# Attention steps regrouped by the tiling of TensorE's array, with K and Q projected into score banks

**Profiler page.** The page is one execution under the profiler, slowest core; times in us unless marked ns, Lnnn a source line. Parts: engine busy times, 40 slices in busy tenths (PEclk is TensorE's granted clock), DMA queues, the critical chain, the costliest instruction groups (busy, mean ns, idle before and its releaser), DMA issues.

```text
span 458.8 us, 9597 instructions
## 1 busy us (share of the span) xinstructions
PE 427.3 (93%) x2769; PEld 310.2 (68%) x2769; DVE 330.8 (72%) x1125; ACT 303.5 (66%) x814; POOL 252.8 (55%) x375
## 2 busy tenths in 40 slices
PE   2899978979999999999999999999999999899996
PEld 1586756756666786676777767667786676569784
DVE  6797678998988738997875599787838998533321
ACT  1475575867878737787786378787728787842553
POOL 4272526967767544775775278676646767700000
PEclk9999997999999999999999999999999999999999
DMA  6971060000010000001000000100000000000611
GB/s 186 244 225 52 20 211 1 1 0 2 1 47 2 0 3 1 3 1 49 1 0 1 0 0 1 46 1 0 0 1 0 1 0 1 1 1 10 174 46 46
DMA packets 24081, 15.85 MB, mean 35 GB/s; under 512 B 7086, under 2 KB 20844, under 8 KB 24044
## 3 DMA queue, kind: packets, MB, share of 16 engines
q1 hardware_dynamic: 24044, 15.44, 11.8%
HBM read 12.29 MB, written 1.05 MB: 29 GB/s over the span
## 4 chain that ended last, share of the span: by engine, by line
PE 69%; DVE 19%; issue 6%; ACT 2%; DVEq 1%; DMA 1%; POOL 0%
PE bank L957 12%; PE bank L941 11%; PE bank L927 10%; PE bank L805 7%; PE bank L966 7%; DVE x_norm L573 5%; PE bank L843 5%; PE bank L807 4%; PE bank L806 4%; PE bank L854 4%; DVE prob L687 3%; DVE stats L560 2%; PE bank L836 2%; DVE probT L702 2%; PE bank L812 2%
## 5 line engine op out<-in xcount | busy, mean ns | idle before, releaser
L378 POOL TENSOR_TENSOR prob<-prob,row_rec 128x512 f32<-128x512 f32 (+3 forms) x256 | 175.8, 720 | 90.0 <-DVE row_rec L694 90.0
L493 ACT ACTIVATE prob<-prob,neg_max 128x512 f32<-128x512 f32 (+3 forms) x256 | 141.6, 558 | 13.4 <-DVE neg_max L687 13.4
L687 DVE CUSTOM_DVE_ANT_0 prob<-bank,mask 128x512 f32<-128x512 f32 (+3 forms) x256 | 113.9, 483 | 1.2
L941 PE MATMUL bank<-ident,prob 128*128 128x128 f32 x640 | 92.5, 275 | 5.0 <-DVE probT L702 4.4
L941 PEld LDWEIGHTS bank<-ident,prob 128*128 128x128 f32 x640 | 73.7, 140 | 19.1 <-issue 3.9
L702 DVE COPY probT<-bank 128x512 f32<-128x512 f32 (+1 forms) x96 | 57.6, 600 | 28.2 <-PE bank L941 28.0
L957 PE MATMUL bank<-probT,v_sb 128*64 128x256 f32 (+3 forms) x512 | 76.0, 439 | 1.8 <-issue 1.8
L502 ACT COPY probT<-bank 128x512 f32<-128x512 f32 (+1 forms) x96 | 49.0, 510 | 27.8 <-PE bank L941 26.5
L957 PEld LDWEIGHTS bank<-probT,v_sb 128*64 128x64 f32 x512 | 34.3, 136 | 47.7 <-issue 42.6
L341 POOL TENSOR_TENSOR st_rstd<-st_var,half_pow 128x4 f32<-128x4 f32 x24 | 24.4, 1017 | 59.1 <-DVE st_var L568 59.1
L481 ACT ACTIVATE k_hi<-bank,consts 128x512 fp32r<-128x512 f32 x32 | 22.0, 687 | 46.2 <-PE bank L807 46.2
(11 more groups left out here) (78 smaller groups left out, 664.6 us busy)
## 6 DMA issues: line engine op xcount, KB each, us to landing
w_sb<-in_L_ffn_w SPq DMA_DIRECT2D x32, 256.0 KB, 3.7
x_res<-in_L_attn_resid_stream SPq DMA_DIRECT2D x4, 256.0 KB, 3.7
xcur_hi<-xT_hi SPq DMA_DIRECT2D x4, 256.0 KB, 2.5
xcur_lo<-xT_lo SPq DMA_DIRECT2D x4, 256.0 KB, 2.6
out_x<-x_res SPq DMA_DIRECT2D x4, 256.0 KB, 2.4
probT<-in_L_attn_W_q SPq DMA_DIRECT2D x1, 512.0 KB, 8.2
probT<-in_L_attn_W_k SPq DMA_DIRECT2D x1, 512.0 KB, 9.1
probT<-in_L_attn_W_v SPq DMA_DIRECT2D x1, 512.0 KB, 7.0
```

Of the source, the lines that this page charges most:

```text
L378: pool.tensor_tensor(chunk, chunk, row_rec[:, p % 2, s:s + 1].broadcast_to([P, P * (qi + 1)]), ALU.mult).then_inc(prob_ready, 1)
L493: act.activation(chunk, chunk, ACT.Exp, bias=neg_max[:, p % 2, s:s + 1], scale=-1.0, accum_out=row_sum[:, p % 2, s:s + 1]).then_inc(exp_do ...
L687: dve.tensor_tensor_reduce(prob[:, p % 2, h, Q_AT[qi]:Q_AT[qi] + w], src, mask[:, S - w:S], -SCALE, BIG, ALU.add, ALU.min, neg_max[:, p % ...
L941: ins = pe.transpose(PT[k % 2][:, at + (qi - key) * P:at + (qi - key + 1) * P], prob[:, p % 2, h, Q_AT[qi] + key * P:Q_AT[qi] + (key + 1) ...
```

**Starting point.**

| what | value |
|---|---|
| time, median of three runs | 460.42 us |
| span of the profiled execution (the page lists no other time of it) | 458.8 us |
| busy: TensorE / its weight loads | 427.3 us (93%) / 310.2 us |
| busy: VectorE / ScalarE / GpSimd | 330.8 / 303.5 / 252.8 us |
| chain that ended last | PE 69%, DVE 19%, issue 6%, ACT 2% |
| in that chain: normalisation on DVE, lines 573 and 560 | 5% and 2% |
| busy in 200 to 240 us: PE / DVE / ACT / POOL | 39.46 / 32.65 / 32.19 / 27.97 us |
| busy in 60 to 100 us: PE / DVE / ACT / POOL | 33.74 / 35.78 / 27.38 / 25.76 us |
| granted TensorE clock there: 200 to 240 / 60 to 100 us | 1.00 / 0.91 |

**Task.**

```python
x = x + 0.5 * ffn(layernorm(x))
h = layernorm(layernorm(x)) * ln_w + ln_b          # [4, 512, 128]
q, k, v = (einsum('bsd,hde->bshe', h, W) + b for W, b in ((W_q, b_q), (W_k, b_k), (W_v, b_v)))
scores = einsum('bqhe,bkhe->bhqk', q, k) * 64 ** -0.5
pattern = softmax(where(causal, scores, -inf), axis=-1)
z = einsum('bhqk,bkhe->bqhe', pattern, v)
x = x + einsum('bqhe,hed->bqd', z, W_o) + b_o
x = x + 0.5 * ffn(layernorm(x))
```

**Modification.** Within a step the work of each engine is put in another order. TensorE does the row-tiled scores first (query tiles 1, 3, 2), then times-V, then all whole-array work: the scores of query tile 0, V, K, transposes, Q, transposes. K and Q no longer pass through `MISC`: they go into score banks 1 and 0 once those are read, with semaphores of their own. ScalarE and VectorE follow that order: all exponentials and maxima first, then the copies of K, Q and transposed probabilities. Both halves of the division by the row sums now run in the step that made the probabilities. The normalisation of the next feed-forward's input is moved to other places of VectorE's list. Arithmetic and the sizes of the matmuls stay.

```diff
+    QI_OF = (1, 3, 2, 0)
...
+        Q_BANK = SCORE[0]
+        K_BANK = SCORE[1]
...
             def step(b, p):
                 g = b * NP + p
-                if not first(b, p, 1):
-                    divide(g - 1, p + 1, 1)
-                if not last(b, p):
-                    first_keys(misc(b, p, "k"), (p + 1) % 2)
                 if first(b, p, PEELED) and p in (2, 4):
                     add_bo(p - 1)
                 divide(g, p, 0)
+                divide(g, p, 1)
+                if not last(b, p):
+                    first_keys(g * 2 + 3, (p + 1) % 2)
...
                 before_1 = not first(b, p, 1)
+                late_z = p == 2 and not first(b, p, NP)
+                for s in range(6):
+                    exp_chunk(g, p, s)
+                if not first(b, p, 2) and not late_z:
+                    evac_z(*before(b, p, 2))
+                exp_chunk(g, p, 6)
+                exp_chunk(g, p, 7)
                 if not last(b, p):
-                    qk_high(misc(b, p, "k"), k_hi, par, C_BK + nxt)
-                exp_chunk(g, p, 0)
-                exp_chunk(g, p, 1)
-                exp_chunk(g, p, 2)
-                if not last(b, p):
-                    qk_high(misc(b, p, "q"), q_hi, par, C_BQ + nxt)
+                    qk_high(g * 2 + 3, k_hi, par, C_BK + nxt, K_BANK)
                 if before_1:
                     evac_pt(*before(b, p, 1), 1)
-                exp_chunk(g, p, 3)
+                if not last(b, p):
+                    qk_high(g * 2 + 4, q_hi, par, C_BQ + nxt, Q_BANK)
                 if before_1:
                     evac_pt(*before(b, p, 1), 3)
-                if not first(b, p, 2):
+                    evac_pt(*before(b, p, 1), 5)
+                if late_z:
                     evac_z(*before(b, p, 2))
-                for s in range(4, CPP):
-                    exp_chunk(g, p, s)
-                if before_1:
-                    evac_pt(*before(b, p, 1), 5)
...
                 before_1 = not first(b, p, 1)
-                if before_1:
-                    reciprocals(g - 1, par, 1)
+                if after_first and p == 2:
+                    add_out(b - 1, 0, misc(b, 1, "out"))
+                for s in range(6):
+                    mask_max(b, p, s)
+                n = b * 2 + (LOOP_NORMS - 2)
+                if after_first and p == 4:
+                    dve.wait_ge(normed, n * TB + TB)
+                reciprocals(g, p % 2, 0)
+                if after_first and 3 <= p <= 5:
+                    if p == 3:
+                        norm_apply(n, 0, b - 1, x_res, x_norm)
+                    if p == 4:
+                        norm_stats(n + 1, 1, b - 1, x_norm)
+                    if p == 5:
+                        norm_apply(n + 1, 1, b - 1, x_norm, x_norm2)
+                if first(b, p, 2):
+                    evac_first_v(p)
+                mask_max(b, p, 6)
+                mask_max(b, p, 7)
...
+                if before_1:
+                    evac_pt(*before(b, p, 1), 0)
+                reciprocals(g, p % 2, 1)
+                if not last(b, p):
+                    qk_low(g * 2 + 3, k_lo, k_hi, par, C_BK + nxt, K_BANK)
+                if before_1:
+                    evac_pt(*before(b, p, 1), 2)
+                if not last(b, p):
+                    qk_low(g * 2 + 4, q_lo, q_hi, par, C_BQ + nxt, Q_BANK)
+                if after_first and p == 2:
                     dve.wait_ge(misc_free, misc(b, 2, "out") + 1)
-                if middle:
-                    dve.wait_ge(normed, middle[0] * TB + TB)
                 if before_1:
                     evac_pt(*before(b, p, 1), 4)
...
+                if after_first and p == 2:
+                    norm_stats(b * 2 + (LOOP_NORMS - 2), 0, b - 1, x_res)
+                if first(b, p, PEELED):
+                    stats_of = {0: (12, 1), 2: (14, 3)}.get(p)
+                    middle = {1: (12, 1), 3: (14, 3)}.get(p)
+                    last_apply = {2: (12, 1), 4: (14, 3)}.get(p)
+                    if middle:
+                        norm_apply(middle[0], 0, middle[1], x_res, x_norm)
+                    if last_apply:
+                        norm_apply(last_apply[0] + 1, 1, last_apply[1], x_norm, x_norm2)
...
             def step(b, p):
                 nb, nxt = (b, p + 1) if p + 1 < NP else (b + 1, 0)
-                for k in range(2):
-
-                    use = k if first(b, p, 1) else misc(*before(b, p, 1), "kq"[k])
-                    pe.wait_ge(misc_free, use + 1)
+                g = b * NP + p
                 before_1 = not first(b, p, 1)
-                scores(b, p, 3)
-                if p == 2 and not first(b, p, NP):
-                    pe.wait_ge(misc_free, misc(b, p, "out"))
-                    out_proj((2, 3), MISC).then_inc(misc_full, 1)
+
+                pe.wait_ge(kq_ready, g * 2 + 2)
+                scores(b, p, 0)
+                if before_1:
+                    pe.wait_ge(s_masked, g * CPP)
                 scores(b, p, 2)
+                pe.wait_ge(s_masked, g * CPP + 2)
+                scores(b, p, 4)
+
+                if not first(b, p, 2):
+                    if first(b, p, 3):
+                        pe.wait_ge(v_first_read, 2)
+                    times_v(*before(b, p, 2))
+
+                pe.wait_ge(k0_ready, g * 2 + 2)
+                pe.wait_ge(s_masked, g * CPP + 4)
+                first_scores(p)
...
-                if not last(b, p):
-                    project_qk(nb, nxt, 1, misc(b, p, "k"))
...
-                else:
-                    if first(b, p, 3):
-                        pe.wait_ge(v_first_read, 2)
-                    times_v(*before(b, p, 2))
-                if not last(b, p):
-                    project_qk(nb, nxt, 0, misc(b, p, "q"))
-                if before_1:
-                    transposes(*before(b, p, 1), 0)
-                    transposes(*before(b, p, 1), 1)
-                scores(b, p, 1)
-                if before_1:
-                    transposes(*before(b, p, 1), 2)
-                scores(b, p, 0)
-                if before_1:
-                    transposes(*before(b, p, 1), 3)
-
-
+                if p == 2 and not first(b, p, NP):
+                    pe.wait_ge(misc_free, misc(b, p, "out"))
+                    out_proj((2, 3), MISC).then_inc(misc_full, 1)
...
                     project_v(t, half).then_inc(misc_full, 1)
+                if not last(b, p):
+                    pe.wait_ge(s_masked, g * CPP + 6)
+                    project_qk(nb, nxt, 1, K_BANK)
                 if before_1:
-                    transposes(*before(b, p, 1), 4)
-                    transposes(*before(b, p, 1), 5)
+                    transposes(*before(b, p, 1), 0)
+                    transposes(*before(b, p, 1), 1)
+                if not last(b, p):
+                    project_qk(nb, nxt, 0, Q_BANK)
+                if before_1:
+                    for k in range(2, 6):
+                        transposes(*before(b, p, 1), k)
```

More of the change, by code:

```diff
@@ L72, in misc @@
         if isinstance(b, int) and b == 0 and p < PEELED:
-            return 2 + 3 * p + (p > 3) + ("k", "q", "v", "x").index(what)
-        if p < 2:
-            return b * 26 + (2 + 3 * p + ("k", "q", "v", "out").index(what))
+            return p + (p > 3) + (what == "x")
+        if p == 1:
+            return b * 10 + (1 + (what == "out"))
         if p == 2:
-            return b * 26 + (9 + ("out", "k", "q", "v").index(what))
-        return b * 26 + (13 + 3 * (p - 3) + ("k", "q", "v").index(what))
+            return b * 10 + (3 + (what == "v"))
+        return b * 10 + (0 if p == 0 else p + 2)
+    QI_OF = (1, 3, 2, 0)
     NORMS = [(b, which) for pair in PAIRS_OF_SEQUENCES for which in (0, 1) for b in pair]
@@ L208, in macaron_kernel @@
         misc_free = sem("misc_free")
+        kq_full = sem("kq_full")
+        kq_ready = sem("kq_ready")
         qk_hi_ready = sem("qk_hi_ready")
@@ L309, in _ @@
             with sp.Fori(1, B) as b:
-                sp.wait_ge(misc_free, b * 26 + (misc(0, 6, "k") - 26))
+                sp.wait_ge(misc_free, b * 10 + (misc(0, 6, "v") - 10))
                 stage_x(b)
@@ L361, in _, with first_keys @@
             add_bo(2)
-            def first_keys(use, par):
-                pool.wait_ge(misc_free, use + 1)
+            def first_keys(count, par):
+                pool.wait_ge(kq_ready, count)
                 for k0, k in ((k0_hi, k_hi), (k0_lo, k_lo)):
@@ L375, in divide @@
                 for s in range(4 * half, 4 * half + 4):
-                    qi, h = TB - 1 - s // 2, s % 2
+                    qi, h = QI_OF[s // 2], s % 2
                     chunk = prob[:, p % 2, h, Q_AT[qi]:Q_AT[qi] + P * (qi + 1)]
@@ L389, in step @@
                 divide(g, p, 0)
+                divide(g, p, 1)
+                if not last(b, p):
+                    first_keys(g * 2 + 3, (p + 1) % 2)
                 if first(b, p, 4):
                     rstd(12 + p, p % 2)
```

(75 more changed lines are left out.)

**Forecast.** TensorE was taken to set the pace. A plain step's gains and losses were to about cancel; normalisation, some 1.5 us in three to five steps less savings elsewhere, gave +1 to +3 us: 461.5 us, range 449 to 473.

**After the run.** New time over old: 1.1017, so slower.

The changed kernel took 506.8 us (505.71 to 509.18) against 460.59 us before on the same chip: ratio 1.1017, interval 1.0986 to 1.1049, 46 us slower.

A forecast was written before the change was run, and what follows sets the result against it.

The forecast's parts named there:

- slower as the likelier side: Whole kernel: chances put at slower 0.50, faster 0.41, the same 0.09.
- TensorE sets the pace: Middle of the attention: TensorE busy 39.46 of 40 us, a step of 9.73 us with only short idle times.
- changes of tiling: Each step: three of six switches between row-tiled and whole-array work go; with refills, a gain of 0.4 us a step.
- 0.4 us behind Q: End of a step: copies behind Q's last matmul, estimated 1.7 us, against 1.4 us of transposes that wait on copies; 0.4 us loss.
- 0.25 us before the scores: Start of a step: query tile 2's scores wait for two 0.42 us maxima, with 0.7 us cover; 0.25 us loss.
- about where it was: Plain step: gains and losses taken together leave its length nearly unchanged.
- the waits of before: Old order's waits in a step, 0.30 us in the step read, which may go too: a possible gain.
- The normalisation term: Ends of early steps and of each sequence's step 2: delayed next maxima cost some 1.5 us in three to five steps.

**Why the prediction was wrong.**

The main cause: the old order let TensorE run ahead of VectorE and ScalarE, and the new one ties it to them at both ends of a step, so that most of what makes VectorE late makes TensorE late too. Before, it waited 0.3 us in the whole run for the maxima ahead of scores; after, 31.3 us, once in each of 32 steps. What such a tie can cost shows one run: with nothing changed in the old kernel but one tile of scores moved to where it needs the step's first two maxima, that wait was 70.2 us and the kernel took 578.02 us instead of 460.26 us.

The 46 us come in four parts, which add up to it within half a microsecond. Only the first was measured by runs of its own; the others are read from step lengths in these runs, of both orders with normalisation left out. That the sum fits so well is in part luck, since not all of the 32 steps are plain ones: the first two lose more, the last ones less.

- Normalisation, 18.8 us: with VectorE's part of it left out of the attention steps the two orders took 479.12 and 451.69 us, a gap of 27.4 us instead of 46.2 us. Half of it, 9.2 us, lies in the first six steps: the times-V of the seventh step starts 15.8 us later than in the old order, and 6.6 us later where both orders leave normalisation out. The rest is some 3 us in each later sequence.
- Plain steps, about 18 us: 10.04 us instead of 9.48 us, 32 times 0.56 us.
- The end of VectorE's loop body, about 6 us for two turns: VectorE stands still for 2.0 to 2.5 us there in both kernels; before, this met a TensorE with other work, after, TensorE waits 2.00 us and then runs times-V at half clock, 4.07 us instead of 2.37 us.
- Input of later sequences that VectorE prepares at the ends of steps 3 and 5 of the first sequence, about 4 us: TensorE waits 1.91 and 1.72 us for the maxima behind it.

The prediction said slower as the likelier side, but 461.5 us with a range to 473 us. Step by step:

- That TensorE sets the pace was right for the old order. That the gain lies in changes of tiling was right too, and its size is small: a plain step of 10.04 us less 0.30 us before the scores and some 0.5 us at the transposes leaves 9.24 us, against 9.48 us: 0.24 us where 0.4 us was put. The Trainium skill, "TensorEngine Tiling (Array Packing)", Tiling Modes, says that a change of tiling mode drains the engine; the trace agrees, with about 0.1 us each (0.27 us from one start to the next at a change, where a pair of the scores before it takes 0.17 us).
- The losses of a plain step, 0.4 us behind Q and 0.25 us before the scores, were nearly the right size, 0.5 and 0.30 us. The first is a wait of the transposes for copies that stand behind the parts of K and Q, which the prediction named; Q itself is hardly waited for (1.9 us in all). With V moved between the transposes a plain step took 9.74 us. The step that failed here is that a plain step ends "about where it was". The prediction's own terms leave 0.25 us a step, 8 us in 32 steps, and it set against them the waits of before, 0.30 us in the step that it read. But that step stands at the turn of the loop, and the wait came once in the whole old run (0.3 us in all). Without that credit, and with the smaller gain, it is 0.56 us.
- The normalisation term failed by its size: "1.5 us in three to five steps", less savings, for what cost 18.8 us more than in the old order. For the first sequence the mechanism was right, work at the ends of early steps that delays the next step's maxima, but each delay was larger: TensorE waited 2.95, 2.83 and 4.49 us for the maxima of steps 2 to 4, and 0.24, 0.17 and 1.91 us with normalisation left out. For the later sequences the sum had only the end of step 2. But there the groups that apply the normalisation (steps 3 and 5) stand in the middle of VectorE's list, ahead of the last maxima and all copies and right behind the reciprocals that set GpSimd going; the same four instructions took 1.71 us in the old place and 3.33 us in the new.
- The loop's end was not in the sum at all, though VectorE's idle 2.04 us stood in the old trace in the very step that was read. An idle time off the path was taken as costing nothing, and it was not asked whether it would still be off the path. The input prepared at the ends of steps 3 and 5 was not in it either.
- The clock was not in the sum. The mean granted clock fell from 0.993 to 0.973, and TensorE's busy time rose 12.2 us for the same matmuls; this lies within the four parts.

One thing the study had wrong at first too: that the wait before the scores is the fault by itself. With these scores moved behind times-V the wait fell to 6.5 us and the kernel stayed as slow, 509.85 us, since VectorE's and ScalarE's lists then came late to the transposes (28.6 us of waits instead of 8.2 us). Two other parts of the change were not run alone: K and Q in score banks, and both halves of the division by the row sums in one step.

**What to carry to other kernels.**

Before an order is changed so that a busy engine asks for another's answer sooner, list all that the other engine does ahead of that answer, occasional work and the loop's turn included: each of these can become a wait, and a wait can cost again in clock, as the one of 2.00 us at the loop's end did here. A tenth of a microsecond for a change of tiling, as here, was cheap against the slack that the interleaving bought. When one wait is taken away and the time stays, look for the same lateness at the next place where the engines meet.

**What the runs showed of the hardware.**

VectorE's normalising instructions depend on what GpSimd does beside them. Four of them in the old kernel, VectorE's timeline, and then GpSimd's in the same stretch:

```profile
185.82 1.71 DVE L573 TENSOR_SCALAR x_norm<-x_res,mean_var,st_rstd  x4
```

```profile
185.74 0.62 POOL L367 TENSOR_TENSOR k_hi<-k_hi,head_rows 128x256 fp32r<-128x256 f32 x1
186.32 0.61 POOL L367 TENSOR_TENSOR k_lo<-k_lo,head_rows 128x256 fp32r<-128x256 f32 x1
```

and in the new one, both again:

```profile
204.18 3.33 DVE L576 TENSOR_SCALAR x_norm<-x_res,mean_var,st_rstd  x4
```

```profile
204.25 3.19 POOL L383 TENSOR_TENSOR prob<-prob,row_rec 128x256 f32<-128x256 f32 x4 [2.22 <-DVE row_rec L697]
```

They end with GpSimd's four divisions. Where GpSimd stood still, in the second feed-forward part of the old kernel, the four took 1.12 us:

```profile
426.35 1.12 DVE L573 TENSOR_SCALAR x_norm<-x_norm,mean_var,st_rstd 128x128 f32<-128x128 f32 x4 [1.12 <-POOL st_rstd L341]
```

The Trainium skill, "SBUF — State Buffer", Who interferes with whom, says that VectorE's two-port modes and GpSimd share a port pair, which one instruction holds to its end while the other blocks; the rows agree (1.12, 1.71 and 3.33 us), and no run here took the divisions away to show it by itself.

The turn of a loop left VectorE idle for 2.04 us before the change and 2.47 us after it (1.97 and 2.41 us at the second turn), with no releaser in the profile. The Trainium skill, "Runtime: NRT & Kernel Launch", Instruction fetch mechanics, says that a taken branch out of the fetched window has to fetch its target first; the idle time fits that, and no run here unrolled the loop to test it.
